# The first group's shared products in a first step of their own, a later bias addition, and a row turn ahead of the third maximum

## The edit

There are four parts. (1) The steps of group 0 and group 1 get an order of their own on TensorE, ScalarE and VectorE: the first two shared products (f = 0 and 1) of group 0 run in the first step, the other two and the down product in the second. (2) Each shared weight has its own semaphore and is split as soon as it has come in; the first products wait for two splits, the down product for the third. The load of x of group 1 is issued ahead of the store of xn, the first expert load and the clearing of the token list. (3) In all steps GpSimd adds the bias only after the last hidden part of group s is split. (4) In a tile with three score blocks TensorE turns the rows of tile t+2 ahead of the third block, and VectorE splits them ahead of the third maximum.

```diff
--- before.py
+++ after.py
@@ -209,7 +209,7 @@
         dve_gate, pe_gate, pool_gate = sem("dve_gate"), sem("pe_gate"), sem("pool_gate")
         st_xn, hi_done, split_done, ht_done, hh_done = sem("st_xn"), sem("hi_done"), sem("split_done"), sem("ht_done"), sem("hh_done")
         ew_in, ew_hi, ew_lo, ew_st = sem("ew_in"), sem("ew_hi"), sem("ew_lo"), sem("ew_st")
-        te_done, weights_in = sem("te_done"), sem("weights_in")
+        te_done, weights_in = sem("te_done"), [sem(f"weights_in{i}") for i in range(3)]
         idx_done, listed_in, lf_done, li_done = sem("idx_done"), sem("listed_in"), sem("lf_done"), sem("li_done")
         cleared, t_hi, numbered = sem("cleared"), sem("t_hi"), sem("numbered")
 
@@ -282,15 +282,15 @@
                 load_x(0, 0)
                 for dst, src in loads:
                     sp.dma_start(dst, src).then_inc(consts, 16)
-                for dst, src in zip(staged, (sh_gate, sh_up, sh_down)):
-                    sp.dma_start(dst, src.rearrange("(k p) f -> p k f", p=P)).then_inc(weights_in, 16)
+                for i, (dst, src) in enumerate(zip(staged, (sh_gate, sh_up, sh_down))):
+                    sp.dma_start(dst, src.rearrange("(k p) f -> p k f", p=P)).then_inc(weights_in[i], 16)
+                load_x(1, 1)
+                store_xn(0)
+                load_ew(0, 0)
                 sp.wait_ge(setup, 1)
                 for part in range(3):
                     sp.dma_start(list_d.rearrange("(a p c) o -> a p (c o)", a=3, p=P)[part], zeros.bitcast(I32)).then_inc(cleared, 16)
-                store_xn(0)
-                load_ew(0, 0)
                 load_cs(0, 0)
-                load_x(1, 1)
 
             def load_ew(n, c):
                 after(sp, ew_lo, 2 * n + c)
@@ -370,7 +370,7 @@
                 if f == 0:
                     pe.wait_ge(t_ev, 4 * s + 4)
                     if known(s, 0):
-                        pe.wait_ge(split_done, 3)
+                        pe.wait_ge(split_done, 2)
                 g, u = gb[2 * (f % 2)], gb[2 * (f % 2) + 1]
                 for dst, w in ((g, wgp), (u, wup)):
                     mm = parts(pe, dst[:, :], [([a[:, k, f * P:(f + 1) * P] for a in w], [a[:, k, :] for a in xT[q]])
@@ -379,6 +379,8 @@
 
             def shared_down(s, j, ks=(0, FC)):
                 pe.wait_ge(h_done, 4 * s + ks[1])
+                if known(s, 0) and j == 0:
+                    pe.wait_ge(split_done, 3)
                 mm = parts(pe, gb[j][:, :], [([a[:, k, j * P:(j + 1) * P] for a in h], [a[:, k, :] for a in wdp])
                                              for k in range(*ks)], first=(ks[0] == 0), last=(ks[1] == FC))
                 if ks[1] == FC:
@@ -460,7 +462,38 @@
                 for j in range(GT):
                     turn(0, j)
 
+            def first_step():
+
+                logits(0, 0)
+                logits_back(0)
+                shared_gu(0, 0, 0)
+                turn_c(0)
+                positions(0)
+                shared_gu(0, 0, 1)
+                qkv(0)
+                for j in range(GT):
+                    turn(1, j)
+
+            def second_step():
+                shared_gu(0, 0, 2)
+                logits(1, 1)
+                shared_gu(0, 0, 3)
+                logits_back(1)
+                shared_down(0, 0, (0, FC - 1))
+                shared_down(0, 1, (0, FC - 1))
+                turn_c(1)
+                positions(1)
+                for j in range(GT):
+                    shared_down(0, j, (FC - 1, FC) if j < 2 else (0, FC))
+                    if j == 0:
+                        qkv(1)
+                    turn(2, j)
+
             def step(s, n, q):
+                if known(n, 0):
+                    return first_step()
+                if known(n, 1):
+                    return second_step()
                 if s is not None:
                     shared_gu(s, 1 - q, 0)
                 if n is not None:
@@ -527,8 +560,8 @@
                 act.activation(chs[:, :], nb[:, :], ACT.Identity, scale=gam[:, 0:1], bias=bet[:, 0:1]).then_inc(ch_hi, 1)
 
             def weights_high():
-                act.wait_ge(weights_in, 48)
-                for (dst, _), src in zip((wgp, wup, wdp), staged):
+                for i, ((dst, _), src) in enumerate(zip((wgp, wup, wdp), staged)):
+                    act.wait_ge(weights_in[i], 16)
                     act.copy(dst[:, :, :], src).then_inc(hi_done, 1)
 
             def turned(n, q, j):
@@ -536,12 +569,39 @@
                 act.copy(xT[q][0][:, :, j * P:(j + 1) * P],
                          tb[1 - j % 2][:, :].rearrange("p (k t) -> p k t", k=KD)).then_inc(t_hi, 1)
 
+            def first_step():
+                weights_high()
+                logits_out(0)
+                expert_high(0, 0)
+                silu(0, 0)
+                hidden_high(0, 0)
+                state_high(0)
+                silu(0, 1)
+                hidden_high(0, 1)
+                expert_high(0, 1)
+                for j in range(GT):
+                    turned(1, 1, j)
+
+            def second_step():
+                silu(0, 2)
+                hidden_high(0, 2)
+                logits_out(1)
+                expert_high(1, 0)
+                silu(0, 3)
+                hidden_high(0, 3)
+                state_high(1)
+                expert_high(1, 1)
+                for j in range(GT):
+                    turned(2, 0, j)
+
             def step(s, n, q):
+                if known(n, 0):
+                    return first_step()
+                if known(n, 1):
+                    return second_step()
                 if s is not None:
                     silu(s, 0)
                     hidden_high(s, 0)
-                if known(n, 0):
-                    weights_high()
                 if n is not None:
                     logits_out(n)
                     expert_high(n, 0)
@@ -735,11 +795,10 @@
                 for j in range(GT):
                     turned_low(0, 0, j)
 
-            def weights_low():
-                for i, ((high, low), src) in enumerate(zip((wgp, wup, wdp), staged)):
-                    dve.wait_ge(hi_done, i + 1)
-                    dve.tensor_tensor(low[:, :, :], src, value(high[:, :, :]), ALU.subtract).then_inc(split_done, 1)
-                dve.wait_ge(split_done, 3)
+            def weights_low(i):
+                high, low = (wgp, wup, wdp)[i]
+                dve.wait_ge(hi_done, i + 1)
+                dve.tensor_tensor(low[:, :, :], staged[i], value(high[:, :, :]), ALU.subtract).then_inc(split_done, 1)
 
             links = [NG * LINKS]
 
@@ -793,7 +852,58 @@
                 dve.tensor_scalar(rows_all[:, :], ids_all[:, :], N - 1, None, ALU.bitwise_and).then_inc(numbered, 1)
                 link(dve.tensor_copy(w_tiles[:, :], nb[:, NRT:2 * NRT]))
 
+            def first_step():
+                weights_low(0)
+                weights_low(1)
+                compressed(0)
+                choose(0)
+                mask_and_gap(0, 0)
+                normed(0)
+                weights_low(2)
+                norm_sums(1, 1)
+                hidden(0, 0)
+                hidden_low(0, 0)
+                scaled(0)
+                state_low(0)
+                expert_low(0, 0)
+                norm(1, 1)
+                hidden(0, 1)
+                hidden_low(0, 1)
+                roped(0, 0)
+                expert_low(0, 1)
+                for j in range(GT):
+                    turned_low(1, 1, j)
+                    if j == 1:
+                        slots(0, 0)
+
+            def second_step():
+                hidden(0, 2)
+                hidden_low(0, 2)
+                norm_sums(2, 0)
+                expert_low(1, 0)
+                hidden(0, 3)
+                hidden_low(0, 3)
+                compressed(1)
+                choose(1)
+                mask_and_gap(1, 1)
+                normed(1)
+                norm(2, 0)
+                scaled(1)
+                state_low(1)
+                expert_low(1, 1)
+                for j in range(GT):
+                    added(0, 0, j)
+                    if j == 0:
+                        roped(1, 1)
+                    turned_low(2, 0, j)
+                    if j == 1:
+                        slots(1, 1)
+
             def step(s, n, q):
+                if known(n, 0):
+                    return first_step()
+                if known(n, 1):
+                    return second_step()
                 more = n is not None and not known(n, NG - 1)
                 if s is not None:
                     hidden(s, 0)
@@ -801,8 +911,6 @@
                 if n is None:
                     count_tiles()
                     find_spots()
-                if known(n, 0):
-                    weights_low()
                 if more:
                     norm_sums(n + 1, 1 - q)
                 if n is not None:
@@ -857,7 +965,9 @@
                 pool.wait_ge(root_chain[per], n + 1)
```

(18 more changed lines are left out.)

## The program it belongs to

```python
# attention (latent, causal, one head of width 64)
c  = (xn @ W_to_kv.T) @ W_compress.T
ch = layernorm(c) * gamma + beta
q, k, v = rope(ch @ W_q_comp.T), rope(k_part), v_part     # kv = ch @ W_kv_comp.T
o  = softmax(causal(q @ k.T / 8)) @ v
z  = o @ W_comp2lat.T
attention = z @ W_to_kv + z @ W_out_res.T + b_out_res
# feed forward: shared part and 16 experts, two for each token
logits = xn @ router_w.T
w, idx = top_k(softmax(logits), 2);  w = w / sum(w)
shared = (silu(xn @ shared_gate) * (xn @ shared_up)) @ shared_down
routed = sum over the two experts of w * (silu(xs @ gate_e) * (xs @ up_e)) @ down_e
ffn    = shared + routed
```

## The kernel as it stood

| | before |
|---|---|
| time, median of 3 runs | 1868.85 us (1866.58 to 1869.12) |
| profiled execution, its own time | 1869.81 us |
| its span | 1868.0 us |
| TensorE busy | 1761.7 us, 94% |
| VectorE busy | 1147.2 us, 61% |
| ScalarE busy | 751.9 us, 40% |
| GpSimd busy | 689.3 us, 37% |
| TensorE busy from 20 to 60 us | 11.0 us of 40 |
| TensorE busy from 110 to 700 us | 574.8 us of 590 |
| TensorE busy from 700 to 1500 us | 774.0 us of 800 |

### Profiler output for the unedited kernel

How to read it: one execution, slowest core, us unless ns; L and a number is a source line. 1 busy time by engine, 2 the same in 40 slices (tenths; PEclk the granted TensorE clock), 3 DMA queues, 4 the chain that set the end, 5 groups by cost and what they waited for, 6 DMA issues and landing times. The chain is left out here.

```text
span 1868.0 us, 28098 instructions
## 1 busy us (share of the span) xinstructions
PE 1761.7 (94%) x8509; PEld 1404.2 (75%) x8509; DVE 1147.2 (61%) x2227; ACT 751.9 (40%) x1287; POOL 689.3 (37%) x676
## 2 busy tenths in 40 slices
PE   2799999999999998999999999999999989999998
PEld 1677777777777776777778777777777767777776
DVE  5777767777777653455555555555555436766675
ACT  2322222222222221433333333333333358888885
POOL 0554455545554552333434333333333320111110
PEclk8799999999999999999999999999999999999999
DMA  7666676566567646545554546555445438899896
GB/s 264 219 190 214 217 224 215 195 222 221 188 191 227 207 150 224 165 149 172 174 176 162 174 154 199 176 176 172 162 155 179 161 65 186 192 242 210 204 219 158
DMA packets 149582, 352.59 MB, mean 189 GB/s; under 512 B 19996, under 2 KB 41564, under 8 KB 149472
## 3 DMA queue, kind: packets, MB, share of 16 engines
q1 hardware_dynamic: 96924, 234.59, 37.4%
q0 software_dynamic: 43968, 104.91, 22.0%
q10 hardware_dynamic: 8580, 11.64, 2.2%
HBM read 208.30 MB, written 146.70 MB: 190 GB/s over the span
## 5 line engine op out<-in xcount | busy, mean ns | idle before, releaser
L1351 POOL DMA_INDIRECT expert_rows<-res,ids_all x143 | 149.7, 1047 | 456.6 <-ACT res L1175 447.4
L1294 DVE TENSOR_REDUCE mx<-emb 128x1 f32<-128x512 f32 (+3 forms) x288 | 175.1, 642 | 108.4 <-PE emb L1096 86.5
L69 PE MATMUL egu<-w,rT_0h 128*128 x576 | 186.8, 406 | 1.2 <-DVE rT_0l L1265 1.2
L69 PE MATMUL egu<-w,rT_1h 128*128 x568 | 182.4, 402 | 0.0
L903 POOL DMA_INDIRECT token_list<-tok,slot x128 | 125.1, 977 | 151.7 <-DVE slot L670 115.8
L1547 ACT ACTIVATE ex<-sc 128x1024 f32<-128x1024 f32 (+4 forms) x176 | 144.9, 823 | 57.8 <-PE sc L1492 50.1
L1271 DVE TENSOR_TENSOR eh<-egu,esg 128x256 f32<-128x256 f32 x143 | 60.7, 424 | 174.3 <-ACT esg L1165 174.3
L1346 POOL DMA_INDIRECT rows<-xn_scratch,rows_all x137 | 132.5, 967 | 47.6 <-issue 43.1
L1612 POOL DMA_DIRECT2D base<-expert_rows x32 | 41.3, 1527 | 265.4 <-DMA base<-base_scratch 244.8
L1165 ACT ACTIVATE esg<-egu 128x256 f32<-128x256 f32 x143 | 54.9, 384 | 187.8 <-PE egu L69 184.9
L1491 PE MATMUL sc<-qh,khl 128*128 128x512 f32 (+3 forms) x288 | 112.9, 392 | 9.0 <-DVE last L1592 2.5
(11 more groups left out here) (285 smaller groups left out, 4652.5 us busy)
## 6 DMA issues: line engine op xcount, KB each, us to landing
w<-expert_parts SPq DMA_DIRECT2D x64, 768.0 KB, 8.3
base<-expert_rows POOLq DMA_DIRECT2D x32, 1024.0 KB, 13.3
expert_parts<-ew_h SPq DMA_DIRECT2D x32, 768.0 KB, 3.5
expert_parts<-ew_l SPq DMA_DIRECT2D x32, 768.0 KB, 5.9
x<-x SPq DMA_DIRECT2D x16, 1024.0 KB, 6.3
xn_scratch<-xn SPq DMA_DIRECT2D x16, 1024.0 KB, 6.6
base_scratch<-xb SPq DMA_DIRECT2D x16, 1024.0 KB, 7.4
base<-base_scratch SPq DMA_DIRECT2D x16, 1024.0 KB, 8.0
```

What stands on the lines that cost most here:

```text
L69: mm = pe.matmul(dst, w, m, start=(first and i == 0), stop=(last and i == len(terms) - 1))
L1294: dve.tensor_reduce(mx[n % 2][:, j, c:c + 1], mb[g % 2][:, 0:width], AX.X, ALU.max).then_inc(m_red, 1)
L1351: pool.indirect_dma_start(parts_d[:, :], bass.IndirectOffsetOnAxis(ap=ids_all[:, t:t + 1], axis=0), res[t % 2][:, :], None, bounds_check=2 ...
```

## Expected

The prediction took TensorE, busy 94% of the span, to bound the kernel. Gains of 14 + 12 + 11 = 37 us, less a little for shifting transfers, gave 1834 us, 8 times in 10 between 1818 and 1852 us.

## Timing with the edit

Faster: a run takes 1.7% less time than it did.

The changed kernel takes 1835.48 us (median of 4 runs, 1832.66 to 1836.52), the kernel before 1867.71 us (4 runs, 1866.14 to 1869.12): 32.2 us less, a ratio of 0.9825 with a 95% interval of 0.9808 to 0.9842. The profiled execution of the changed kernel took 1834.49 us with a span of 1832.7 us.

The account below looks back on a forecast made before the run.

Parts of the forecast that it names:

- the start: First two steps: two shared products fill TensorE's 21.88 us hole and the first step's chain ends sooner; net 14 us.
- the bias: Steady steps: GpSimd's bias additions moved behind h_l no longer slow the subtractions; 12 of 16.6 us of TensorE waits.
- the maxima: Tiles with a third maximum: four transposes fill TensorE's wait for it, 27 x 0.43, counted as 11 us.
- a little for transfers that shift: Unsized deduction from the 37 us sum for transfers that shift, leading to 1834 us.
- The way to the other side: Later bias releases x late, 14 steps wait some 3 us each: 42 lost, 25 won, 1886 us; chance of slower 0.04.
- a first step that ends sooner: First step's chain for group 1 ends near 55 instead of 64 us through the earlier x transfer; 9 us more.
- moved products: Two shared products moved into the idle hole at the start; they free about 11 us after 64 us.
- new idle time: Second step: less TensorE work over the same VectorE chain (compress, choose, norm); about 6 us of new TensorE idle time.

## Afterwards

### Why the prediction came out right, and where its steps missed

The prediction said 1834 us, as the sum of three gains: 14 us at the start, 12 from the bias and 11 from the maxima. The change took the kernel from 1867.71 to 1835.48 us. Two marks cut the run: the third group's step (its first product with its turned x) ends the start, and the steady steps run from there to the first turned rows of the routed stage. The cause is idle time taken from TensorE at three places that do not depend on each other: each part of the change alone took 8.4, 12.8 and 12.2 us off, 33.4 in sum against 32.2 together. That the total came within 2 us of the forecast is in part luck: the start gave 5.6 us less than forecast, the other two some 2 us more, and about 2 us had been taken off for transfers.

The maxima, forecast 11 us: right (27 times 0.43 us is 11.6, not 11). With three score blocks in a tile and two PSUM buffers, the third block waited some 0.55 us for a maximum, 14.7 us in 27 waits. Four transposes that have to be done anyway now stand in that wait. TensorE's timeline, first in the kernel before, then in the changed one:

```profile
905.10 0.61 PE L1096 MATMUL emb<-khl,qh 128*128 128x512 f32 x2
906.27 0.51 PE L1096 MATMUL emb<-khl,qh 128*128 128x512 f32 x1 [0.56 <-DVE mx L1294]
906.62 0.60 PE L1055 MATMUL etb<-ident,rows 128*128 128x128 f32 x4
```

```profile
882.31 0.62 PE L1208 MATMUL emb<-khl,qh 128*128 128x512 f32 x2
882.77 0.60 PE L1167 MATMUL etb<-ident,rows 128*128 128x128 f32 x4
883.48 0.50 PE L1208 MATMUL emb<-khl,qh 128*128 128x512 f32 x1
883.82 0.38 PE L1189 MATMUL ehb<-ident,eh 128*128 128x128 f32 x2
```

The third block still starts 1.17 us after the first, in both kernels, so it still waits for the maximum. Of 0.56 us of idle time 0.11 us are left (from 883.37 to 883.48), too short for the view to show in brackets. By estimate 27 of these are 3 us, which is why 14.2 us of shown waits went and the routed stage fell by 11.1 us, from 784.1 to 773.0. VectorE splits the turned rows ahead of the third maximum now; nobody waits longer for that.

The bias, forecast 12 us of 16.6 us of waits: the mechanism was right, and the size came out right only because two errors met. The waits were for two subtractions of VectorE that make low parts: chs, of the scaled state, and h_l, of the hidden values. With GpSimd's bias addition at its old place the one for chs took 1.60 us; away from it 0.69 us. At 306 us the one for h_l beside it took 1.66 us, where its median is 0.69. Which instructions suffer is seen at the new place, where the addition meets others. VectorE's instructions (duration ns min/median/max), first in the kernel before, then in the changed one:

```profile
L650 DVE TENSOR_TENSOR chs<-t,chs x16: 1076/1600/1609, 56.1 to 678.6; 64x512 fp32r<-64x512 f32 x16
...
L676 DVE TENSOR_TENSOR t<-tb,cs x16: 673/675/681, 60.0 to 682.6; 128x512 f32<-128x512 f32 x16
L681 DVE TENSOR_TENSOR qks<-t,t x16: 677/680/684, 60.9 to 683.4; 128x512 f32<-128x512 f32 x16
```

```profile
L710 DVE TENSOR_TENSOR chs<-t,chs x16: 687/689/691, 43.2 to 657.3; 64x512 fp32r<-64x512 f32 x16
...
L736 DVE TENSOR_TENSOR t<-tb,cs x16: 675/680/682, 53.9 to 661.7; 128x512 f32<-128x512 f32 x16
L741 DVE TENSOR_TENSOR qks<-t,t x16: 684/1776/1783, 54.7 to 662.8; 128x512 f32<-128x512 f32 x16
```

The product with one input in PSUM stays at 0.68 us beside the addition, the sum of two SBUF tiles goes from 0.68 to 1.78 us. The Trainium skill, "SBUF — State Buffer", section "Who interferes with whom", says that a VectorE instruction with two SBUF inputs contends with a GpSimd instruction that reads SBUF. The trace agrees: 0.68 and 1.78 us. The Trainium skill, "SBUF — State Buffer", section "Summary: rules for kernel authors", adds that the second of the two to issue blocks until the first is done; the durations here do not show whether the block was whole.

The first error: the waits shown for chs and h_l were taken as all that the overlap costs. With the addition cut to 64 of 512 columns at its old place (seven eighths of it left out), the steady steps took 596.2 instead of 620.4 us, so the overlap cost 24 us and not at most 16.6. The difference stands at the same waits. TensorE's timeline at one wait for chs in the kernel before, and at the same place with the short addition:

```profile
305.63 0.39 PE L69 MATMUL gb<-wd_h,h_l 128*128 128x512 f32 x1
306.49 0.50 PE L436 MATMUL nb<-chs,wqk_h 128*128 128x512 f32 x1 [0.47 <-DVE chs L650]
306.82 0.39 PE L437 MATMUL nb<-chs,wqk_l 128*128 128x512 f32 x1
```

```profile
295.89 0.39 PE L69 MATMUL gb<-wd_h,h_l 128*128 128x512 f32 x1
296.12 0.39 PE L436 MATMUL nb<-chs,wqk_h 128*128 128x512 f32 x1
296.35 0.40 PE L437 MATMUL nb<-chs,wqk_l 128*128 128x512 f32 x1
```

Without a wait the products start 0.23 us apart, though each record is 0.39 us long, because they overlap. At the wait the starts are 0.86 and 0.33 us apart: 0.73 us are lost where the bracket shows 0.47. The product ahead runs out with nothing behind it and the one after it starts alone, and both count as busy time. By estimate, 0.26 us more at each of the 26 waits in these steps is 7 us; with the 15.3 us shown that is 22 of the 24.

The second error: "a little for transfers that shift" was not little. The later addition releases x some 4 us later; SyncE issues the expert weights' load behind that of x, and ScalarE, which never waited for it in the steady steps before, waits for it 32.4 us in all in the changed kernel. With the late addition alone, the step with the longest such wait, 6.0 us, took 44.5 us, where a step without one took 39.7. With the addition late and the expert load put ahead of the load of x, the steady steps took 596.8 instead of 608.1 us, and the kernel 1841.3 instead of 1855.3 us. So the changed kernel wins 14.8 us in these steps and leaves about 9 (605.6 against 596.8) with its late loads. The way to the other side that the prediction named, each step waiting for a late load, was there in kind, but it was the expert weights behind x that came late; VectorE never waited for x itself.

The start, forecast 14 us: too large. The third group's step came 6.3 us sooner, and the part alone took 8.4 us off the time. The forecast was 9 us from a first step that ends sooner and 5 from the second (11 us of moved products less 6 of new idle time); measured are 2.7 and 3.6. The step that failed is the estimate that the first step's chain ends near 55 instead of 64 us; it ended at 61.3. Its reason, the earlier transfer of x, was worth 3 us at most: the load of x for the second group was issued at 25.79 instead of 28.75 us. Three things then held the chain. ScalarE's first expert split waited 9.38 us for its load, until 36.82 us, and the first activation of the hidden values stands behind it; VectorE, whose norm comes later in its order, waited 1.40 us for that activation; no run moved this one. The first bias addition is not delayed in that step and met the expert split (2.88 instead of 1.76 us) and the norm (4.74 instead of 1.91 us); delaying it too began the turns 4.1 us sooner. And the turned tiles (the turned x of the second group) stand behind the split of the second expert half, which waits for its load; with that split behind them as well, the second step began at 55.7 us. Yet the third group's step then came only at 96.7 instead of 98.9 us, and the time was no better (1838.1 against 1832.8 us): the second step is bound by VectorE's chain of compress, choose and norm, where TensorE waits 4.0 us for the compressed state (cn) in the changed kernel and 5.5 us in that run.

The forecast 6 us of new idle time in the second step were 3.6 (4.9 us in three waits, against 1.3 before), but the clock was left out; with the ends around the waits it makes up, by estimate, the other 4 of some 7 us that the second step gives back. The stretches of the changed kernel (length, busy us of each engine, granted clock, DMA share, GB/s):

```profile
30.00:40.00 10.00, 9.86 (x58) 8.01 (x57) 8.36 (x25) 3.15 (x3) 2.06 (x4) 1.00 1.05 384
40.00:50.00 10.00, 2.48 (x6) 1.16 (x4) 9.00 (x8) 2.00 (x4) 9.64 (x9) 0.63 0.73 254
50.00:60.00 10.00, 2.54 (x10) 1.74 (x11) 7.43 (x11) 3.06 (x4) 0.68 (x1) 0.50 1.02 345
60.00:70.00 10.00, 10.00 (x42) 7.97 (x41) 3.49 (x13) 2.39 (x4) 6.01 (x6) 0.84 1.01 328
70.00:80.00 10.00, 10.00 (x47) 8.12 (x46) 7.43 (x17) 3.18 (x4) 4.69 (x5) 1.00 0.43 146
80.00:90.00 10.00, 5.43 (x28) 3.64 (x27) 9.22 (x28) 2.14 (x2) 7.29 (x8) 0.68 0.56 196
```

After the first step's holes the granted clock is 0.50, the 1.2 GHz level, and the second step's first products start 0.41 to 0.58 us apart instead of 0.23, much as in the kernel before at 64 us. It falls again after the wait for cn, to 0.68 on average from 80 to 90 us, where in the kernel before it was 1.00. That TensorE's clock falls to 1.2 GHz when it idles is what the Trainium skill, "TensorE: Matmul & The Clock Gate", section "What's actually happening", states; the trace agrees, with 0.50 from 50 to 60 us, behind and between waits of 5.51, 2.06 and 3.92 us.

Open: no run takes the low clock apart from the waits of the second step, and none takes the late loads out of the changed kernel itself.

### What to carry to other kernels

When an engine's work is moved later so that it no longer meets another's, ask what its end releases, and what stands behind that in the queue's order: here a load that had nothing to do with the addition came late, and it cost 9 to 12 us of the 24 to be had. Take the size of a contention from the length of whole steps with the contender cut short, not from the waits that it shows: each wait of TensorE cost about 0.26 us more than its bracket, in records that count as busy. Work moved into a hole gains only what the chain behind the hole allows; follow that chain to the next step, with its waits and with the clock that the holes leave behind. A wait that no longer shows can still be there below the length that the view prints: compare start to start.

### What the runs showed of the hardware

That a wide GpSimd addition lengthens a VectorE sum of two SBUF tiles from 0.68 to 1.78 us, and leaves one with a PSUM input at 0.68, was expected in kind, not in size. It was not expected that this would cost TensorE 24 us in 14 steps while only 15.3 us showed as waits for the lengthened instructions; the starts at the waits show most of the rest. A norm of four 128x512 instructions with scalar operands, one SBUF input each, took 4.74 instead of 1.91 us beside the addition, so instructions with one SBUF input can suffer as well, as did the copy of 252 columns (0.28 us in the kernel before against a median of 1.01 us in the changed one).
